# Cross-attention and FFN on one core: context moved first, gate and up scaled apart, the last pair's rests all on DVE

### What is the reference?

```python
x = x + attention(layernorm(x), ctx)
x = x + ffn(layernorm(x))

# attention: einsums with Wq, Wkv, Wout; heads of 64
sim = einsum('bhdi,bhdj->bhij', q, k)
attn = softmax(sim, axis=-1)
out = einsum('bhij,bhdj->bhid', attn, v)
out = einsum('oc,bcn->bon', Wout, out) + bout
# ffn, INTER = 704
g = einsum('th,ih->ti', xf, gate_w) * gate_s
u = einsum('th,ih->ti', xf, up_w) * up_s
out = einsum('ti,hi->th', silu(g) * u, down_w) * down_s
```

### What does the change do?

The unrolled scripts of all five engines before and behind the loop are written anew; the order in the loop is the same. Four things in them are new.

- The context is loaded first and moved by itself (mvc), and the first keys and values wait only for it.
- Gate and up weights are loaded early, on semaphores of their own, and scaled in two items (scale_g, scale_u).
- In the last pair all eight rests are r_lo on DVE (before: 3a, 1b, 3b and 1a on DVE, the other four on POOL). Where that is so, the exponential is written back into the PSUM tile of the scores, p_hi and the rest read it there, and the tile is free after r_lo.
- The last pair's FFN is in one piece (gu:1, gu:0, down), and no longer in gu:2, gu:3, gu:1, down and down:1.

```diff
-WARM, PAD, WARM_N = 14,4, 32
+WARM, PAD, WARM_N = 14,8, 32
-KEEP = {('k', 0, 'b', 0): 6, ('mx', 1, 'b', 0): 5, ('mx', 0, 'b', 0): 4, ('mx', 0, 'a', 0): 4, ('ffn', 3, '', 0): 3, ('gu', 2, '', 31): 5, ('down', 0, '', 31): 4}
+KEEP = {('set_b', 0, '', 0): 6, ('mx', 1, 'b', 0): 4, ('mx', 0, 'a', 0): 4, ('ffn', 3, '', 0): 2}
...
 PE_BEFORE = script("""
-    set_t.0/n3 set_a.0/w3 set_b.0/w2 k:b.0/f0 k:a.0/h3 mx:1b.0/w21 mx:0b.0/w30 mx:0a.0/w32 ffn:3.0/n1 mt:b.0/n0
+    set_a.0/w0 set_t.0/n6 set_b.0/w2 k:a.0/f3 k:b.0/h1 mx:1b.0/w23 mx:0b.0/w10 mx:0a.0/w23 ffn:3.0/n1 mt:b.0/n0
...
 ACT_BEFORE = script("""
-    ones:0.0 load_kvo.0 xn.0 c_hi.0 x_hi.0 xn.1 wout_t.0 c_hi.1 ones:1.0 load_gate.0 c_hi.2 load_down.0 k_hi:b.0
-    k_hi:a.0 xn.2 x_hi.1 x_hi.2 scale_gu.0 scale_d.0 ffn_hi:3.0 max_row:b.0 xn.3 x_hi.3 c_hi.3 g_hi:b.0 ffn_hi:0.0
+    load_kvo.0 load_gate.0 c_hi.0 xn.0 ones:1.0 x_hi.0 c_hi.1 wout_t.0 load_down.0 k_hi:a.0 xn.1 k_hi:b.0
+    scale_u.0 x_hi.1 scale_g.0 ones:0.0 c_hi.2 max_row:b.0 ffn_hi:3.0 g_hi:b.0 scale_d.0 xn.2 ffn_hi:0.0
...
 DVE_BEFORE = script("""
-    ones:2.0 stats.0 mean.0 eps.0 stats.1 mean.1 nmr.0 eps.1 nmr.1 ones:3.0 stats.2 mean.2 eps.2 stats.3 nmr.2
-    mean.3 eps.3 split_a.0 nmr.3 split_b.0 k_lo:b.0 k_lo:a.0 max:2b.0 max:0b.0 max:1b.0 max:3b.0 max:0a.0 max:1a.0
+    ones:2.0 ones:3.0 stats.0 mean.0 stats.1 eps.0 nmr.0 mean.1 eps.1 split_a.0 stats.2 nmr.1 mean.2 split_b.0
+    k_lo:a.0 k_lo:b.0 eps.2 max:3b.0 max:2b.0 max:1b.0 max:0b.0 max:1a.0 max:0a.0 ffn_lo:3.0 stats.3 nmr.2 mean.3
...
 SP_BEFORE = script("""
-    load_x.0 load_c.0 load_x.1 load_q.0 load_c.1 load_x.2 load_x.3 move.0 load_c.2 load_up.0 move_hi:a.0
+    load_c.0 load_q.0 load_x.0 load_x.1 load_c.1 load_up.0 mvc.0 load_x.2 move.0 load_c.2 move_hi:a.0 move_lo:b.0
...
 PE_AFTER = script("""
-    mt:a.31/n5 av:1a.30/w3 s:3a.31/w2 s:2a.31/w0 s:1b.31/w3 av:0a.30/w2 xt.29/n3 av:0b.30/w3 av:1b.30/w2
-    s:3b.31/w1 s:1a.31/w0 gu:1.29/n7 s:0b.31/w2 s:0a.31/w0 down.28/n3 g:a.31/f0 yt.30/n3 s:2b.31/w2 gu:0.29/w3
-    av:0a.31/w0 av:1a.31/w2 av:0b.31/w1 av:1b.31/w3 down.29/n3 xt.30/n2 yt.31/n0 gu:1.30/n7 gu:0.30/w2 xt.31/n2
-    gu:2.31/n6 gu:3.31/n3 gu:1.31/n0 down.30/n1 down.31/n5 down:1.31/c5
+    mt:a.31/n4 mt:b.31/n0 s:3a.31/w2 av:0a.30/w3 s:2a.31/w0 xt.29/n2 s:1b.31/w3 av:0b.30/w2 s:3b.31/w1 av:1b.30/w2
+    gu:1.29/n7 s:1a.31/w0 s:0b.31/w2 down.28/n6 s:0a.31/w1 g:a.31/h0 gu:0.29/w3 s:2b.31/w2 yt.30/n2 av:0a.31/w0
+    av:1a.31/w1 av:0b.31/w2 av:1b.31/w3 down.29/n3 xt.30/n4 yt.31/n7 gu:1.30/n0 gu:0.30/w3 xt.31/n4 gu:1.31/n3
+    gu:0.31/w2 down.30/n2 down.31/n5
...
 DVE_AFTER = script("""
-    h_lo:0.28 rsum:0a.30 norm:0a.30 r_lo:3a.31 rsum:0b.30 xt_lo.29 norm:0b.30 rsum:1b.30 norm:1b.30 r_lo:1b.31
-    gate:1.29 up:1.29 r_lo:3b.31 finish.28 h_lo:1.29 r_lo:1a.31 x2.30 g_lo:a.31 stats2.30 mean2.30 gate:0.29
+    rsum:0a.30 norm:0a.30 r_lo:3a.31 r_lo:3b.30 xt_lo.29 rsum:0b.30 norm:0b.30 r_lo:1b.31 r_lo:2a.31 rsum:1b.30
+    norm:1b.30 gate:1.29 up:1.29 r_lo:3b.31 r_lo:1a.31 finish.28 h_lo:1.29 r_lo:0b.31 r_lo:0a.31 g_lo:a.31
+    gate:0.29 x2.30 up:0.29 r_lo:2b.31 stats2.30 h_lo:0.29 mean2.30 rsum:0a.31 rsum:1a.31 eps2.30 norm:0a.31
...
+        def stays(e, u):
+            return isinstance(e.g, int) and e.off // 2 + 2 * e.g == NPAIR - 1 and ("r_lo", u, whose(e), NPAIR - 1) in DONE
...
                             reader, of = READER[kind]
+                            if kind == "s" and pair == NPAIR - 1 and ("r_lo", k, who, pair) in DONE:
+                                reader = "r_lo"
...
             def move_pair(pr, k):
...
+                context_moved = isinstance(pr.g, int) and 2 * pr.g + pr.off == 0
...
+                    if context_moved:
+                        sp.dma_start(xc[0:D, slot, 0:2, :], own[:, 0:2, :]).then_inc(mv_x[slot], 16)
+                        sp.dma_start(xc[D:P, slot, 1, :], own[:, 1, :]).then_inc(mv_x[slot], 16)
...
+            def move_context(e, k):
+                pr = At(0, 2, 0, NPAIR)
+                sp.wait_ge(done["c_lo"], count("c_lo", pr))
+                for odd in (1, 0):
+                    own = stage[odd * D:(odd + 1) * D, 0]
+                    sp.dma_start(xc[0:D, odd, 2:4, :], own[:, 2:4, :]).then_inc(mv_c[odd], 16)
+                    sp.dma_start(xc[D:P, odd, 3, :], own[:, 2, :]).then_inc(mv_c[odd], 16)
...
+            def context_here(e):
+                if isinstance(e.g, int) and 4 * e.g + e.off < 2:
+                    pe.wait_ge(mv_c[e.off], X_MOVES)
+                else:
+                    pe.wait_ge(mv_x[e.off % 4], e.landed(4, X_MOVES))
...
             def keys(e, k, where):
...
-                pe.wait_ge(mv_x[slot], e.landed(4, X_MOVES))
+                context_here(e)
...
             def exps(e, u):
...
+                dst = in_bank("s", e, u) if stays(e, u) else p_f[:, e.off % 2, u].rearrange("p h n -> p (h n)")
+                nc.scalar.activation(dst, in_bank("s", e, u), ACT.Exp).then_inc(done["exp"], 1)
...
             def p_rest_taken(e, u):
...
+                src = in_bank("s", e, u) if stays(e, u) else row(p_f[:, e.off % 2, u])
+                V.tensor_tensor(row(p_lo[:, e.off % 2, u]), src, row(p_hi[:, e.off % 2, u]),
                                 ALU.subtract).then_inc(done["r_lo"], 1)
```

More of the change, by code:

```diff
@@ L87 @@
[L87 to L91, removed]
@@ new lines @@
+    s:1a.0/w1 s:1b.0/w3 s:0b.0/w0 mx:0a.1/w12 s:0a.0/w3 mx:0b.1/w20 g:b.1/h3 s:2b.0/w1 ffn:4.0/n1 mx:1a.1/w12
+    av:1a.0/w3 mt:b.1/n0 ffn:1.0/w1 mt:a.1/n4 av:0b.0/w3 k:b.2/f0 s:3a.1/w2 s:2a.1/w1 mx:1b.2/w32 k:a.2/h0
+    av:0a.0/w1 g:a.1/f2 s:1a.1/w3 s:3b.1/w1 s:1b.1/w0 mx:0a.2/w32 s:0b.1/w1 av:1b.0/w0 mx:0b.2/w23 g:b.2/h1
+    s:0a.1/w0 s:2b.1/w2 ffn:5.0/n1 yt.0/n0 mx:1a.2/w23 ffn:2.0/w1 av:1a.1/w3 mt:b.2/n0 av:0b.1/w2 mt:a.2/n7
+    k:b.3/f0 s:3a.2/w3 s:2a.2/w1 mx:1b.3/w32 k:a.3/h0 av:0a.1/w1 g:a.2/f2 s:1a.2/w3 s:1b.2/w0 s:3b.2/w1
@@ new lines @@
+    mx:0a.5/w23 s:0b.4/w1 av:1b.3/w0 g:b.5/h1 mx:0b.5/w32 xt.2/n1 down.1/n0 s:0a.4/w3 s:2b.4/w1 gu:1.2/n0
+    mx:1a.5/w32 gu:0.2/w1 yt.3/n4 mt:a.5/n1 mt:b.5/n5 av:1a.4/w3 av:0b.4/w2 k:b.6/h0 s:3a.5/w2 s:2a.5/w1
+    mx:1b.6/w32 k:a.6/h0 av:0a.4/w1 g:a.5/f2 s:1a.5/w3 s:3b.5/w1 s:1b.5/w0 mx:0a.6/w32 s:0b.5/w1 av:1b.4/w0
+    mx:0b.6/w23 g:b.6/h1 down.2/n1 xt.3/n0 mt:b.6/n5 s:0a.5/w3 s:2b.5/w2 gu:1.3/n0 yt.4/n1 mx:1a.6/w32 gu:0.3/w1
+    av:1a.5/w3 mt:a.6/n0 av:0b.5/w2 k:b.7/f0 s:3a.6/w3 s:2a.6/w1 mx:1b.7/w23 k:a.7/h0 av:0a.5/w1 g:a.6/h2
@@ new lines @@
+    s:1a.6/w3 s:3b.6/w1 s:1b.6/w0 mx:0a.7/w32 s:0b.6/w1 av:1b.5/w0 g:b.7/h1 mx:0b.7/w23 down.3/n0 s:0a.6/w2
+    xt.4/n0 s:2b.6/w1 mx:1a.7/w32 mt:b.7/n1 gu:1.4/n0 yt.5/n1 gu:0.4/w1 mt:a.7/n1 av:1a.6/w2 av:0b.6/w3 k:b.8/f0
+    s:3a.7/w2 s:2a.7/w1 mx:1b.8/w23 k:a.8/h0 av:0a.6/w1 g:a.7/f2 s:1a.7/w3 s:3b.7/w1 s:1b.7/w0 mx:0a.8/w23
+    s:0b.7/w1 av:1b.6/w0 g:b.8/h1 mx:0b.8/w23 xt.5/n1 down.4/n0 s:0a.7/w2 s:2b.7/w1 gu:1.5/n1 mx:1a.8/w23
+    gu:0.5/w1 yt.6/n5 mt:b.8/n0 mt:a.8/n4 av:1a.7/w3 av:0b.7/w2 k:b.9/f0 s:3a.8/w3 s:2a.8/w1 mx:1b.9/w32 k:a.9/h0
@@ new lines @@
+    max_row:a.0 x_hi.2 k_hi:b.1 exp:3a.0 exp:2a.0 p_hi:3a.0 k_hi:a.1 exp:3b.0 xn.3 g_hi:a.0 exp:1a.0 exp:1b.0
+    exp:0b.0 p_hi:2a.0 exp:0a.0 p_hi:1b.0 c_hi.3 g_hi:b.1 exp:2b.0 p_hi:0b.0 p_hi:0a.0 p_hi:1a.0 ffn_hi:4.0
+    p_hi:2b.0 max_row:b.1 max_row:a.1 ffn_hi:1.0 p_hi:3b.0 k_hi:b.2 exp:3a.1 exp:2a.1 p_hi:2a.1 p_hi:3a.1 k_hi:a.2
+    g_hi:a.1 x_hi.3 exp:1a.1 exp:3b.1 exp:1b.1 p_hi:1a.1 xn.4 exp:0b.1 p_hi:0b.1 g_hi:b.2 exp:0a.1 exp:2b.1
+    p_hi:1b.1 p_hi:0a.1 xn.5 ffn_hi:5.0 ffn_hi:2.0 p_hi:3b.1 max_row:b.2 p_hi:2b.1 max_row:a.2 k_hi:b.3 exp:3a.2
@@ new lines @@
+    max_row:a.4 c_hi.7 h_hi:0.1 k_hi:b.5 exp:3a.4 exp:2a.4 xn2.2 p_hi:2a.4 k_hi:a.5 g_hi:a.4 exp:1a.4 exp:3b.4
+    exp:1b.4 p_hi:3a.4 exp:0b.4 p_hi:0b.4 p_hi:1a.4 g_hi:b.5 p_hi:1b.4 xt_hi.2 exp:0a.4 exp:2b.4 tanh:1.2
+    p_hi:0a.4 p_hi:2b.4 p_hi:3b.4 tanh:0.2 max_row:a.5 h_hi:1.2 max_row:b.5 xn.8 x_hi.8 h_hi:0.2 k_hi:b.6 exp:3a.5
+    exp:2a.5 c_hi.8 p_hi:2a.5 k_hi:a.6 g_hi:a.5 exp:1a.5 exp:3b.5 exp:1b.5 p_hi:3a.5 exp:0b.5 p_hi:1a.5 p_hi:3b.5
+    xn2.3 g_hi:b.6 p_hi:0b.5 max_row:b.6 xt_hi.3 exp:0a.5 exp:2b.5 tanh:1.3 p_hi:1b.5 p_hi:2b.5 p_hi:0a.5 h_hi:1.3
@@ new lines @@
+    xn.9 tanh:0.3 max_row:a.6 x_hi.9 h_hi:0.3 k_hi:b.7 exp:3a.6 exp:2a.6 p_hi:3a.6 k_hi:a.7 p_hi:2a.6 g_hi:a.6
+    exp:1a.6 exp:3b.6 exp:1b.6 p_hi:1a.6 exp:0b.6 xn2.4 p_hi:1b.6 g_hi:b.7 p_hi:0b.6 exp:0a.6 xt_hi.4 exp:2b.6
+    max_row:b.7 p_hi:0a.6 tanh:1.4 c_hi.9 h_hi:1.4 tanh:0.4 max_row:a.7 p_hi:2b.6 p_hi:3b.6 h_hi:0.4 k_hi:b.8
+    exp:3a.7 exp:2a.7 xn2.5 p_hi:2a.7 k_hi:a.8 g_hi:a.7 exp:1a.7 exp:3b.7 exp:1b.7 p_hi:3a.7 exp:0b.7 p_hi:1b.7
+    p_hi:0b.7 g_hi:b.8 p_hi:3b.7 xt_hi.5 exp:0a.7 exp:2b.7 tanh:1.5 p_hi:0a.7 p_hi:1a.7 tanh:0.5 max_row:a.8
@@ L131 @@
+    max_row:b.8 h_hi:1.5 p_hi:2b.7 h_hi:0.5 k_hi:b.9 exp:3a.8 exp:2a.8 p_hi:2a.8 k_hi:a.9 p_hi:3a.8
 """)
 DVE_BEFORE = script("""
[L133 to L136 removed]
@@ L137 @@
[L137 to L146, removed]
@@ L147 @@
```

(71 more changed lines are left out.)

203 lines of the change are left out of this document (88 added, 115 removed).

### What did one profiled run look like?

How to read it: one execution, slowest core, us unless ns; L and a number is a source line. 1 busy time by engine, 2 the same in 40 slices (tenths; PEclk the granted TensorE clock), 3 DMA queues, 4 the chain that set the end, 5 groups by cost and what they waited for, 6 DMA issues and landing times.

```text
span 871.7 us, 32645 instructions
## 1 busy us (share of the span) xinstructions
PE 828.2 (95%) x12535; PEld 646.0 (74%) x12535; DVE 754.3 (87%) x1274; ACT 765.5 (88%) x1055; POOL 756.2 (87%) x577
## 2 busy tenths in 40 slices
...
GB/s 203 145 138 49 94 105 100 103 98 64 90 118 117 101 100 86 86 86 114 114 90 107 79 79 101 114 113 86 102 88 72 110 114 105 88 95 50 85 14 20
DMA packets 67087, 83.37 MB, mean 96 GB/s; under 512 B 12048, under 2 KB 38032, under 8 KB 67024
## 3 DMA queue, kind: packets, MB, share of 16 engines
...
## 4 chain that ended last, share of the span: by engine, by line
PE 52%; DVE 20%; ACT 9%; issue 9%; DMA 3%; SPq 3%; POOL 3%; ACTq 0%; DVEq 0%; POOLq 0%
PE duo L732 10%; PE duo L733 9%; DVE nmax L1090 6%; PE duo L870 5%; PE duo L744 5%; ACT p_f L959 4%; PE duo L767 4%; PE duo L769 4%; PE duo L768 4%; PE duo L855 3%; PE duo L813 3%; DVE late L1174 2%; PE duo L790 2%; DVE late L1197 2%; PE duo L807 2%
## 5 line engine op out<-in xcount | busy, mean ns | idle before, releaser
L1269 POOL TENSOR_TENSOR p_lo<-p_f,p_hi 128x1024 f16<-128x1024 f32 x250 | 531.0, 2140 | 12.5 <-ACT p_hi L891 11.7
L1090 DVE TENSOR_REDUCE nmax<-duo 128x4 f16<-128x1024 f32 x256 | 307.1, 1218 | 49.3 <-PE duo L744 48.4
L959 ACT ACTIVATE p_f<-duo 128x1024 f32<-128x1024 f32 x256 | 252.3, 1029 | 26.2 <-PE duo L733 16.0
L891 ACT ACTIVATE p_hi<-p_f 128x1024 f16<-128x1024 f32 x256 | 264.4, 1059 | 0.4
L732 PE MATMUL duo<-xc,km 128*128 128x256 f16 x1024 | 237.4, 274 | 6.7 <-DMA km<-kk_lo 2.5
L733 PE MATMUL duo<-xc,km 72*128 72x256 f16 x1024 | 236.9, 273 | 0.0
L767 PE MATMUL duo<-g_hi,p_hi 128*128 128x65 f16 x2048 | 197.8, 194 | 2.6 <-DVE g_lo L1119 1.0
L768 PE MATMUL duo<-g_lo,p_hi 128*128 128x64 f16 x2048 | 197.8, 192 | 0.0
L769 PE MATMUL duo<-g_hi,p_lo 128*128 128x65 f16 x2048 | 197.6, 193 | 0.0
L767 PEld LDWEIGHTS duo<-g_hi,p_hi 128*128 128x128 f16 x2048 | 186.6, 97 | 6.2 <-DVE nmax L1090 2.2
L768 PEld LDWEIGHTS duo<-g_lo,p_hi 128*128 128x128 f16 x2048 | 186.1, 98 | 0.8
...
## 6 DMA issues: line engine op xcount, KB each, us to landing
km<-kk_hi SPq DMA_DIRECT2D x128, 256.0 KB, 3.9
km<-kk_lo SPq DMA_DIRECT2D x128, 128.0 KB, 2.4
...
```

The costliest lines, as they stand in the source:

```text
L891: return nc.scalar.activation(o, i, ACT.Copy)
L959: nc.scalar.activation(p_f[:, e.off % 2, u].rearrange("p h n -> p (h n)"), in_bank("s", e, u), ACT.Exp).then_inc(done["exp"], 1)
L1090: V.tensor_reduce(nmax[:, e.off % 2, it, 4 * odd:4 * odd + 4], in_bank("mx", e, it, odd).rearrange("p (h n) -> p h n", n=N), AX_X, ALU.max ...
L1269: G.tensor_tensor(row(p_lo[:, e.off % 2, u]), row(p_f[:, e.off % 2, u]), row(p_hi[:, e.off % 2, u]), ALU.subtract).then_inc(done["p_lo"], 1)
```

### How fast was the old version?

| | |
|---|---|
| time, median of 3 | 876.31 us (873.52 to 876.61) |
| the profiled execution | 873.5 us, span 871.7 us |
| PE busy | 828.2 us (95%) |
| DVE, ACT, POOL busy | 754.3, 765.5, 756.2 us |
| PE busy, 0 to 40 us | 4.45, 6.52, 7.12, 8.14 us in the four stretches of 10 us |
| PE busy, 300 to 780 us | 472.05 of 480 us |
| PE busy, 820 to 860 us | 8.76, 9.17, 8.96, 9.38 us in the four stretches of 10 us |

### What was predicted before the run?

The prediction took PE, about 98% busy, to fill the steady loop, which is left alone. It summed 876.3 us, less 3 at the front and 0 (-2 to +2) at the tail, to 873.3 us, range 866.5 to 878.5.

### What happened to the run time?

The edit hardly moved the run time (-0.35%).

The kernel after takes 873.11 us (median of 20 runs), the kernel before took 876.46 us in 20 runs beside it. The ratio is 0.9965 (95% interval 0.9955 to 0.9976), which is 3.1 us faster (2.1 to 3.9). The profiled executions have spans of 869.5 and 871.7 us.

The account below looks back on a forecast made before the run.

Parts of the forecast that it names:

- the gain forecast for the front: Before the loop: keys starting earlier were to save 3 us (0 to 5), handed on by the DVE chain behind them.
- I give the keys about 12 us: Front: first keys were to start at about 12 us, where they started at 14.92, needing only the context.
- the blocked split: Front: the key weights' split waited in DVE's order behind the third load of x, until 12.71; the new order frees it.
- its way to slower: Front and tail: context moves queue behind 1.4 MB of weights, DVE and held PSUM tiles cost 3 us: 879.5 us.
- nothing to speak of: Last FFN, end of gate and up products to finish: 7.6 us in one piece against 7.8 before.
- 34 products at 0.11 us: Last FFN: the products' term in the 7.6 us forecast for one piece.
- the forecast's own sum: Last FFN: five passes of about 0.67 us, some 0.5 us of waits and 34 products at 0.11 us, together 7.6 us.
- from -1 to +1 us at the last g_lo: Tail: DVE gets some 2 us more, POOL loses four rests, so g_lo comes within 1 us of where it is.
- 13.7: Tail, DVE's rests after the change: 2 x 1.99 + 8 x 1.22 = 13.7 us, against 11.9 before.
- The forecast's average of 1987: Tail: one of DVE's six old rests takes 1987 ns on average from SBUF beside POOL; from PSUM 1215 ns.
- The fear that the held PSUM tiles would stop PE: Tail: the scores' tiles stay full until the rest is taken, which can hold PE up.
- 0 (tail): Last pair: rests on DVE and FFN in one piece together were to change the time by 0 us (-2 to +2).

### Why was the prediction right or wrong?

The forecast was 873.3 us and the time 873.11. That nearness is luck: the gain forecast for the front did not come, and one not forecast came behind the loop, of about the same size.

**Main cause.** The change gains 3.1 us mainly because two waiting items left the head of an engine's queue. Neither move is among the four things listed under the change; both are in its new scripts. With nothing but these two moved in the old kernel it ran 3.9 us faster (2.4 to 5.5), and the whole change runs 3.1 us faster (2.1 to 3.9). From a fixed item right behind the loop to the last finish the traces give 2.7 us to the two moves and 3.5 to the whole change. One is DVE's finish of pair 30: it waits for products that PE makes last, and the gates of pair 31 stood behind it for 2.97 us. Moving it alone gave 2.8 us (1.7 to 3.9). The other is ACT's rounding of the last pair's context, which stood 1.09 us for its load right behind the loop; with it moved the next rest of the values (g_lo) follows after 6.98 us and not after 8.50, and 0.3 us of that is given back further on.

**The front: forecast 3 us faster; measured 1.1 us slower (0.2 to 2.0)** with the new front alone. The step that failed is "I give the keys about 12 us": the wait for the moved context was put at too little. The part about the blocked split (the split of the key weights stood behind DVE's wait for the third load of x) was right: the split ended at 9.55, where the keys had waited for it until 14.92. But the keys then waited for the context until 14.93, since its last move was waited for 4.62 us from its issue; the moves in the first 20 us of the old kernel took 3.0 and 3.2 (median). The forecast named a queue behind the gate and up weights as its way to slower. Their larger parts had landed at about 8.3 and 10.7 us, while the down weights, which it didn't name, were issued at 8.63, 5.5 us earlier than before, and landed at about 13.4. A queue behind weights is consistent with this and not shown by itself: with the gate and up weights loaded later, gate and down weights were still in flight, and the keys started at 14.69. The Trainium skill (DMA: Bandwidth & Descriptors, "Queues, rings and completion order") says that the semaphore's write lands only after every earlier write of that DMA engine, across its queues. A move issued behind weights would be late by that rule; the 4.62 us fit it, and no run here shows it alone. What the forecast didn't have at all is that PE came out of this stretch at the lower clock (512 columns in 0.43 us, though the granted clock reads 1.00): four keep-busy products took 1.89 us and not 1.04, twice, ahead of the row maxima, and the first scores start 2.1 us later. How much of the 2.1 us is the clock's was not parted from the new order of the keys and of what waits for them.

**The last FFN: forecast 7.6 us against 7.8, "nothing to speak of"; the trace has 5.9.** The step that failed is "34 products at 0.11 us", an overlap. The 34 are 17 of pair 30 and 17 of pair 31; the first 17 ran from 860.83 to 862.84 beside the last gates and ups on DVE, and only the last 17 stand in the chain, with 2.03 us. With 17 the forecast's own sum is 3.35 + 0.5 + 1.87 = 5.7. Worse, it didn't ask why the old form took 7.8 us. The answer stood in the old trace, 2.97 us of DVE idle until the finish of pair 30. The new scripts have the later finish along with the one piece. The one piece is not what helps: with the three parts kept and only the finish moved the kernel ran 2.8 us faster (1.7 to 3.9), and g_lo of the last batch to the last finish took 25.61 us, against 25.63 in the whole change and 27.04 before.

**The wait behind the loop was missed**: 1.5 us. The forecast called everything outside the front and the last pair unchanged, though all scripts behind the loop were written anew.

**The rests on DVE (all eight of the last pair, read from PSUM): forecast from -1 to +1 us at the last g_lo, and that held.** A rest from PSUM takes 1224 ns, as forecast, but with hardly a rest of POOL beside it. DVE's rests from 800 us on took 13.2 us, where the forecast had 13.7 and the old kernel 11.9. The forecast's average of 1987 for a rest from SBUF hides two sizes: read one by one in the old trace, three beside POOL's rests took 2.97, 2.41 and 2.90 us, and three away from them 1.22. Two of these ran beside POOL's additions, and then POOL's three took 5.33 us, where one takes 1.0 on average. The Trainium skill (GPSIMD Engine Reference, "Specifications") says that GpSimd shares its SBUF interfaces with VectorE, in contention with instructions of two SBUF inputs; these rows agree. The stretch from g_lo b.29 to g_lo a.31 shrank by 0.56 us against the old kernel. No run changed the rests alone, so this is the new scripts and the rests together. The fear that the held PSUM tiles would stop PE did not come true: PE was busy 27.50 us of the 30 from 820 to 850, and 26.89 before.

So the sum was -3 (front) and 0 (tail); measured were +1.1 with the new front alone (0.2 to 2.0) and -3.3 with the part behind the loop alone (1.7 to 4.9).
